# Norming a unit ahead of the maxima in the slots of an attention stage that have scores

## The edit

In the slots with `slot % 3 < 2`, which are those with scores, `unit_normed` is issued between `normalise` and `maxima`; in the other slots it stays where it was, and there are no maxima there. No instruction is added or removed. Since q and k are four of six units, the order of two instructions groups differs in three slots of six.

```
             bh, h = at_slot(slot, 1)
             if bh is not None and head_of(h) is not None:
                 normalise(bh, head_of(h))
+            bu, u = unit_behind(slot, 1)
+            normed = bu is not None and unit_of(u)[0] != "v"
+            ahead_of = slot % 3 < 2
+            if normed and ahead_of:
+                unit_normed(bu, u)
             if b is not None and head_of(n) is not None:
                 maxima(b, head_of(n))
-            bu, u = unit_behind(slot, 1)
-            if bu is not None and unit_of(u)[0] != "v":
+            if normed and not ahead_of:
                 unit_normed(bu, u)
             bu, u = unit_behind(slot, 0)
             if bu is not None:
```

## The program it belongs to

```
q, k, v = x @ Wq + bq, x @ Wlk + blk, x @ Wlv + blv        # 16 heads of 128
q, k    = rope(rmsnorm(q) * qn_w), rope(rmsnorm(k) * kn_w) # norm per row and head
ck, cv  = folded entries (64), from softmax-weighted groups of 4 rows of x
for each head:
    local  = softmax(q k^T / sqrt(128) + causal and band mask) @ v
    sparse = softmax over the best 8 of (q ck^T / sqrt(128) + mask) @ cv
    out   += ((local + sparse) / 2) @ Wo
x = norm(x + out + bo)
```

## Where the time went without the edit

| what | value |
|---|---|
| time, median of 3 runs | 1685.73 us (1682.52 to 1691.07) |
| profiled execution | 1679.1 us, span 1677.0 us |
| PE busy | 1532.6 us (91%) |
| DVE busy | 1060.4 us (63%) |
| ACT busy | 772.4 us (46%) |
| POOL busy | 781.4 us (47%) |

### One profiled run, no edit

One profiled execution on the slowest core, in us unless ns is written; L12 is line 12 of the kernel. 1 busy time (PEld: TensorE's weight loads), 2 busy tenths in 40 slices (PEclk: granted clock), 3 DMA queues, 4 the chain that ended last, 5 costly groups with the idle time before them and its releaser, 6 DMA issues. The chain is left out here.

```text
span 1677.0 us, 23645 instructions
## 1 busy us (share of the span) xinstructions
PE 1532.6 (91%) x7335; PEld 1115.7 (67%) x7370; DVE 1060.4 (63%) x2782; ACT 772.4 (46%) x1900; POOL 781.4 (47%) x903
## 2 busy tenths in 40 slices
PE   7899769999999999999997889989989998999998
PEld 6889547877787787647465556656656667855646
DVE  4798447777777776633344767767767775743331
ACT  3566357877777777411111434434444444421010
POOL 4997145656656565400014656756756752210101
PEclk9999879999999999999999999999999999999999
DMA  8444393322322330530022000000000015000000
GB/s 307 158 179 177 121 379 126 126 101 101 126 86 92 126 128 24 184 145 1 0 90 63 1 1 1 1 1 1 1 1 1 1 60 194 1 1 1 13 1 13
DMA packets 38204, 131.35 MB, mean 78 GB/s; under 512 B 6240, under 2 KB 22880, under 8 KB 25664
## 3 DMA queue, kind: packets, MB, share of 16 engines
q1 hardware_dynamic: 38080, 129.85, 20.8%
HBM read 107.81 MB, written 22.02 MB: 77 GB/s over the span
## 5 line engine op out<-in xcount | busy, mean ns | idle before, releaser
L1821 PE MATMUL ps<-big,x_and_work 128*128 128x512 f32 x384 | 187.1, 610 | 0.0
L126 POOL TENSOR_TENSOR x_and_work<-x_and_work 128x512 f32<-128x512 f32 (+1 forms) x22 | 23.8, 1084 | 324.3 <-DVE x_and_work L118 323.8
L821 ACT ACTIVATE x_and_work<-ps 128x512 f32<-128x512 f32 (+1 forms) x68 | 40.6, 597 | 237.6 <-PE ps L711 237.6
L1626 POOL TENSOR_TENSOR x_and_work<-x_and_work 128x512 f32<-128x512 bf16 x64 | 74.1, 1157 | 142.9 <-DVE x_and_work L1669 142.9
L1846 PE MATMUL ps<-consts,x_and_work 128*128 128x128 f32 x528 | 86.6, 288 | 53.1 <-POOL x_and_work L1803 30.6
L2321 POOL TENSOR_TENSOR big<-big,consts 128x4 f32<-128x4 f32 x64 | 65.4, 1021 | 146.0 <-DVE big L2133 142.1
L937 DVE TENSOR_TENSOR x_and_work<-ps,x_and_work 128x512 f32<-128x512 f32 (+1 forms) x66 | 45.6, 691 | 138.5 <-PE ps L717 137.7
L711 PE MATMUL ps<-x_and_work,side 128*128 128x512 f32 (+1 forms) x272 | 130.2, 601 | 0.0
L1237 PE MATMUL ps<-ring,xq 128*128 128x512 f32 x384 | 117.2, 436 | 12.0 <-issue 6.1
L717 PE MATMUL ps<-x_and_work,side 128*128 128x512 f32 (+1 forms) x272 | 128.0, 593 | 0.0
L746 PE MATMUL ps<-big,x_and_work 128*128 128x256 f32 (+1 forms) x544 | 127.1, 387 | 0.0
(11 more groups left out here) (336 smaller groups left out, 4117.2 us busy)
## 6 DMA issues: line engine op xcount, KB each, us to landing
ring<-blocks SPq DMA_DIRECT2D x48, 1024.0 KB, 5.0
blocks<-ring SPq DMA_DIRECT2D x20, 1024.0 KB, 3.8
wproj<-blocks SPq DMA_DIRECT2D x8, 1024.0 KB, 12.6
side<-in_f_wg SPq DMA_DIRECT2D x2, 2112.0 KB, 11.5
side<-in_f_wu SPq DMA_DIRECT2D x2, 2112.0 KB, 14.8
big<-in_b_wproj SPq DMA_DIRECT2D x1, 4096.0 KB, 29.1
big<-in_f_wd SPq DMA_DIRECT2D x2, 2048.0 KB, 16.5
big<-in_b_wq SPq DMA_DIRECT2D x1, 2048.0 KB, 12.8
```

What stands on the lines that cost most here:

```text
L1626: nc.gpsimd.tensor_tensor(sp[:, pair % 2, :], ybf[:, pair % 2, :], mbf[:, pair % 2, :], ALU.add)
L1821: last = nc.tensor.matmul(ps[:, PJ_BANK[u % 2], :], xT[b % 2][:, c, t * P:(t + 1) * P], wt[:, c, cols], start=c == 0, stop=c == HC - 1)
```

## Forecast, written ahead of the run

It took a cross-engine loop in each slot of stage four as the bound, no engine being saturated. Terms 0.8 + 0.5 - 0.8 = 0.5 us per six slots, times 15, about 7 us on 1685.7: 1692 us, range 1677 to 1706.

## Measured

The edit cost 1.2% of the run time.

The changed kernel takes 1702.22 us (median of 5 runs, 1700.01 to 1707.29) against 1685.38 us; the ratio is 1.0121, 95% interval 1.0101 to 1.0141. So it is 17 us slower by the medians, and 17 to 24 us by the interval. Nearly all of it lies in this stage: from the first maxima to the last it took 486.1 us before (909.7 to 1395.8) and 506.8 us after (911.1 to 1418.0), while the span grew from 1677.0 to 1699.2 us.

A forecast was written before the change was run, and what follows sets the result against it.

The forecast's parts named there:

- Three terms: Stage four, per six slots: first q loses 0.8 us, first k loses 0.5, second k gains 0.8; sum 0.5 us slower.
- the gain of 0.8 us for the second k: Second k's slot: normed ahead of the maxima, its rotation comes 1.1 us earlier; 0.8 us of that credited as gain.
- this gate: Second k's slot: the head's own transposes behind the rotation wait for other things, so 0.8 of 1.1 us was credited.
- The idle time of VectorE: First k's slot: VectorE idle over 1 us, maxima end about 2 us later; 0.5 us booked, as ScalarE waits for GpSimd anyway.
- The loss of the first q: First q's slot: maxima start 0.7 to 0.8 us later, squares queue behind their exponentials; about 0.8 us onto the loop.
- The two losses: Later maxima in stage four: about 0.8 us where the first q is normed, 0.5 us where the first k is.
- the 12 us of gain: Second k's slots in stage four: 0.8 us credited for the earlier rotation in each of 15 slots.

## Review

### Why the forecast had the direction right and the size too small

The main cause of the slowdown: with the norming in front, the maxima come later where the first q and the first k are normed, and with them the exponentials and everything that ScalarE's queue holds behind them. Measured by the step from the power of one unit to the power of the next, the loop lost 7.6 us behind the first q and 4.8 us behind the first k, 12.4 of the 20.8 us by which the stage grew. In the slot of the first q the maxima began 0.83 us later after the power and the sums of the unit's squares 0.69 us later. The Trainium skill says of such queues (PSUM — Partial Sum Buffer, section "Engine vs sequencer instructions") that those of ScalarE, VectorE and GpSimd are strict FIFO. The trace agrees: the bias was on the unit by 1317.59, and its squares started only at 1317.99, behind the exponentials that began at 1317.03. With the first q alone moved that step grew by the same 0.51 us, and with the first k alone that one by the same 0.31. That later maxima cost time by themselves was shown on the second k: with a stand-in multiplication put in front of the maxima there instead of behind them, and the rotation equally early in both runs, the loop lost about 0.76 us per slot, an upper price, since the stand-in ran 1.21 us and the norming runs 0.69.

The other 8.4 us lie behind the second k. By estimate 4.8 of them go with TensorE's clock, which stood at the lower of its two levels, 1.2 instead of 2.4 GHz, for 30.7 us of these steps instead of 17.1; in kernels that leave these steps alone each such us made them 0.35 us longer. The other 3.6 us appear only with all three kinds moved and are not explained.

- **Three terms added up; their signs decided.** The forecast was +0.8 us where the first q is normed, +0.5 for the first k and -0.8 for the second k, 0.5 us per six slots and about 7 us in all. Measured were +0.51, +0.32 and +0.60 us, the last +0.25 without the estimated part of the clock. Moving one kind at a time gave 1691.2, 1692.5 and 1690.2 us, all slower than before; the three ratios less one sum to 1.4%, beside 1.2% for all three together.
- **The step that failed is the gain of 0.8 us for the second k.** TensorE waited for GpSimd's rotation in that slot, 30.6 us over the stage, and the forecast credited most of an earlier rotation as time saved. Right behind the unit's transposes in TensorE's queue come those of the head, which wait for VectorE's normalisation. With the second k rotated raw, as soon as the power was there, and the maxima left in place, the unit's transposes came 1.08 us earlier in the slot that was read and the head's did not move; the kernel took 1682.7 us against 1685.5, no measurable difference (0.9967 to 1.0013), and the loop gained about 0.25 us per slot where the clock was equal. The wait had mostly changed its releaser: 30.6 us for GpSimd fell to 7.6, while those for VectorE's normalisation rose from 10.8 to 27.0 and for ScalarE's evictions from 4.6 to 10.0. The forecast named this gate and still booked 0.8 of 1.1 us. It also put no price on the later maxima in this slot. With the second k alone moved the two came out near even: -0.23, 0.03 and -0.23 us in the three steps with an equal clock.
- **The clock was not in the forecast.** With the second k alone moved the kernel took 1690.2 us, and its step grew by 8.2 us in the trace; TensorE stood at the lower clock for 41.0 us of it instead of 17.1, which accounts for all of that. A straight-line fit over the 95 executions on record, with one offset per kernel and one price per us at the lower clock, gives 0.38 us as that price, 0.3 us (2 either way) for this move and 13 us (3 either way) for all three together. Its mean clock was 0.970 and that of the kernel before 0.975.
- **The idle time of VectorE was rightly not counted in full.** In the slot of the first k it stood idle 1.1 us for the power. With that kind alone moved, its waits for the power rose from 2.2 to 20.2 us, but the step there grew by only 4.7 us in all, because ScalarE was held by GpSimd's sparse part most of that time. The forecast put 0.5 us per slot and 0.32 was measured.
- **The loss of the first q was seen, and put too high**, 0.8 us instead of 0.51: the squares are held up by the exponentials as forecast, but before the change they had lain ready for VectorE a little ahead of their use (1297.75 plus 0.63, used at 1298.53).
- **That the time fell into the range is partly luck.** The two losses were put too high by about 7 us together, which offset part of the 12 us of gain that did not come, and the time that went with the clock was not foreseen.
- **Open:** why the clock stands low for longer when the second k is moved (that part of the loss is measured, not explained), and where the 3.6 us come from that are left behind the second k with all three moved. The shares of the first q and first k are firm; that of the second k rests on the estimate for the clock.

### What to carry to other kernels

When an engine waits for A, look at what it waits for next before an earlier A is booked as a gain: here a second wait 1.3 us later in TensorE's queue swallowed most of it. Putting a piece first in an engine's queue delays the piece that was first, and the price is set by everything that other engines queue behind that one. Measure such a loop by the step between two occurrences of the same instruction, not by the sum of one engine's waits: 18 us of new VectorE waits went with a growth of about 5 us where the first k moved, and 2 us of them with one of 8 us where the first q did. And read the granted clock beside each step before its growth is put down to the order: where the second k alone moved, 8 us of growth went with the clock.

### What the runs showed that was not expected

The same multiplication of 128x512 took 0.68 us with GpSimd at rest, 1.10 us beside GpSimd's subtractions and 1.21 us when it started beside the rotation. The Trainium skill (SBUF — State Buffer, section "SBUF: two separate sides") tells of a pair of ports that VectorE and GpSimd share, which one of them holds for a whole instruction. The trace agrees that they slow each other: in the run with the multiplication ahead, the rotation's piece L1800 beside it took 0.90 us instead of 0.46. In the kernel after, three of the 15 normings of the first q took 1.52 us instead of 0.68, and the step behind these grew by 0.82 us, against 0.29 to 0.56 us behind the other twelve.
